# Weight splits held until x is normalised and shared with ScalarE; first head's work spread over 48 blocks; routed rows in two PSUM banks instead of four

**Trace summary.** One profiled execution on the slowest core, in us unless ns is written; L12 is line 12 of the kernel. 1 busy time (PEld: TensorE's weight loads), 2 busy tenths in 40 slices (PEclk: granted clock), 3 DMA queues, 4 the chain that ended last, 5 costly groups with the idle time before them and its releaser, 6 DMA issues.

```text
span 1391.1 us, 41835 instructions
## 1 busy us (share of the span) xinstructions
PE 1318.7 (95%) x17363; PEld 863.9 (62%) x17363; DVE 1209.1 (87%) x2139; ACT 1196.0 (86%) x1912; POOL 1157.6 (83%) x1194
## 2 busy tenths in 40 slices
PE   3898889999999999999999999999999999999997
PEld 1676555666665666666666666666656666666665
DVE  7688889898989888998989898989898899989883
ACT  2776569899899989998899999998999899988986
POOL 5686659898898889897989798988988898979866
PEclk9999999999999999999999999999999999999998
DMA  6000202121111202020203021211212020202101
GB/s 229 1 1 19 61 8 51 26 51 32 44 41 31 51 19 66 17 66 15 70 10 73 2 54 31 49 34 34 50 25 58 18 67 17 65 10 72 32 3 31
DMA packets 38876, 56.82 MB, mean 41 GB/s; under 512 B 9184, under 2 KB 20864, under 8 KB 38016
## 3 DMA queue, kind: packets, MB, share of 16 engines
q1 hardware_dynamic: 38688, 54.16, 15.5%
HBM read 11.01 MB, written 1.05 MB: 9 GB/s over the span
## 4 chain that ended last, share of the span: by engine, by line
PE 53%; POOL 17%; ACT 13%; DVE 11%; issue 5%; DMA 1%; SPq 1%; POOLq 0%; ACTq 0%; DVEq 0%
PE ps_s L682 10%; PE ps_s L683 9%; PE ps_a L479 9%; POOL pl L1299 9%; PE ps_o L710 5%; PE ps_o L709 5%; PE ps_o L707 5%; ACT ph L877 5%; ACT pf L885 3%; ACT ps_s L888 3%; DVE max_p L1030 2%; POOL turn L1279 2%; POOL swapped L1277 2%; PE ps_a L502 2%; POOL qk_lo L1271 1%
## 5 line engine op out<-in xcount | busy, mean ns | idle before, releaser
L1299 POOL TENSOR_TENSOR pl<-pf,ph 128x512 f16<-128x512 f32 x640 | 731.0, 1158 | 141.4 <-ACT pf L885 137.5
L1030 DVE TENSOR_REDUCE max_p<-ps_a 128x1 f32<-128x512 f32 x1024 | 688.9, 683 | 92.7 <-PE ps_a L479 80.4
L877 ACT ACTIVATE ph<-ps_s 128x1024 f16<-128x1024 f32 x512 | 529.9, 1035 | 89.0 <-PE ps_s L683 84.3
L707 PE MATMUL ps_o<-v,ph 128*128 128x65 f16 x4096 | 447.7, 192 | 1.2 <-POOL pl L1299 1.0
L709 PE MATMUL ps_o<-v,ph 128*128 128x64 f16 x4096 | 448.2, 193 | 0.0
L710 PE MATMUL ps_o<-v,pl 128*128 128x65 f16 x4096 | 446.8, 192 | 0.0
L707 PEld LDWEIGHTS ps_o<-v,ph 128*128 128x128 f16 x4096 | 380.4, 96 | 67.0 <-POOL pl L1299 1.8
L709 PEld LDWEIGHTS ps_o<-v,ph 128*128 128x128 f16 x4096 | 376.3, 96 | 69.0 <-issue 0.3
L682 PE MATMUL ps_s<-qm,km 128*128 128x512 f16 x1024 | 387.9, 379 | 11.2 <-DVE pl L1170 9.4
L479 PE MATMUL ps_a<-km,qm 128*128 128x512 f16 x1024 | 388.9, 380 | 5.6 <-DVE max_p L1030 5.2
L683 PE MATMUL ps_s<-qm,km 66*128 66x512 f16 x1024 | 389.7, 381 | 0.0
(11 more groups left out here) (164 smaller groups left out, 1396.5 us busy)
## 6 DMA issues: line engine op xcount, KB each, us to landing
swapped<-turn SPq DMA_DIRECT2D x256, 64.0 KB, 2.1
km<-qk_hi SPq DMA_DIRECT2D x32, 128.0 KB, 2.4
qm<-qk_hi SPq DMA_DIRECT2D x32, 128.0 KB, 2.4
qm<-qk_lo SPq DMA_DIRECT2D x32, 128.0 KB, 2.4
km<-qk_hi SPq DMA_DIRECT2D x64, 64.0 KB, 2.0
qm<-qk_hi SPq DMA_DIRECT2D x16, 256.0 KB, 3.5
km<-qk_lo SPq DMA_DIRECT2D x16, 256.0 KB, 4.1
w_sb<-w SPq DMA_DIRECT2D x2, 1024.0 KB, 6.7
```

The lines of the kernel that those rows point to most:

```text
L707: mm(dst[:, 0:OW], ph[:, L % 4, c], v_sb[a][:, kt, 0:OW], start=(kt == 0 and qt == 0), stop=False, skip_group_check=True)
L877: nc.scalar.activation(ph[:, L % 4, :].rearrange("p (i q) -> p i q", i=2), ps_s[:, L % 2, :, :], ACT.Exp, scale=SCALE)\
L1030: V.tensor_reduce(max_p[:, U % 2, qt, kc:kc + 1], src, AX.X, ALU.max).then_inc(aux_free, 1)
L1299: G.tensor_tensor(pl[:, L % 4, c], pf[:, n % PF, :], ph[:, L % 4, c], ALU.subtract).then_inc(pl_pool, 1)
```

**Starting point.**

| what | before |
|---|---|
| median time | 1392.47 us |
| the profiled execution | 1392.84 us, span 1391.1 us |
| busy: PE, DVE, ACT, POOL | 95%, 87%, 86%, 83% |
| TensorE busy in 0 to 20, 20 to 40, 40 to 60 us | 7.19, 10.65, 16.26 us |
| TensorE busy in 120 to 200 us, in four steps of 20 us | 18.45, 15.27, 18.29, 16.47 us |
| last gate SiLU of the experts on ScalarE | 194.58 us |

**Computes.**

```python
xn = layernorm(x)                                   # x: 2048 x 128
# attention: 16 heads of 64
q, k, v = heads(xn @ w_qkv.T)
q = q * cos + rotate_half(q) * sin + fenc           # fenc = fourier @ w_fproj.T + b_fproj
k = k * cos + rotate_half(k) * sin + fenc
s = (softmax(q @ k.T / 8) @ v) @ w_out.T + b_out
# mixture of experts, 64 experts of 32 hidden units, top 8, and 2 shared experts of 256
probs = softmax(xn @ router_w + router_b)
tw, ti = top_k(probs, 8); tw = tw / sum(tw)
routed = sum_e cw_e * (silu(xn @ w1_e + b1_e) @ w2_e + b2_e)   # cw_e: tw of expert e, or 0
shared = sum_i silu(xn @ sw1_i + sb1_i) @ sw2_i + sb2_i
out = x + s * silu(routed + shared)
```

**Change tried.**

1. GpSimd no longer splits expert weights as they land. It waits until all of x is normalised (`xn_ready`, 4). The high parts of both shared weights and of the routed first layer are made by ScalarE instead.
2. The mixed blocks are 48 (chunks 2 to 4) instead of 32: q/k projections go to blocks 4, 11, 18, 25, v to 7, 14, 21, 28, row maxima from block 22 on. 35 items lie in the blocks instead of 30, so 4 instead of 9 follow behind. The combine weights' splits and the bounds move to other blocks.
3. Routed rows use two banks of `ps_h` (`[:, n % 2, 0]`) instead of four; the other two hold the first head's items and the bounds up to block 40, after which these use `ps_a`. The up product of row n now waits for the weighting of row n-2 instead of n-4.

```diff
-MIXED = 2 * NBR
-PROJ_BLOCK = (1, 5, 9, 13)
-V_BLOCK = (3, 7, 11, 15)
+MIXED = 3 * NBR
+PROJ_BLOCK = (4, 11, 18, 25)
+V_BLOCK = (7, 14, 21, 28)
+MAX_BLOCK = 22
+TURN_BLOCK = 43
...
-    for B in range(NBR + 1, MIXED):
-        room = 1 + (B > NBR and B % 2 == 0)
+    for B in range(MAX_BLOCK, MIXED):
+        room = 1 + (B > 40 and B % 2 == 0)
...
         def aux_bank(k):
-            if k < ONE:
-                return ps_a[:, 0, :]
-            return ps_a[:, (k - 1) % 2 if k < RING else k % 3, :]
+            return ps_h[:, k % 2, 1, :] if k < RING else ps_a[:, k % 3, :]
...
             def up(tc, j, n):
                 if n >= 2:
                     pe.wait_ge(sil_ready, min(n - 1, SHARED))
-                if n >= SHARED + 4:
-                    pe.wait_ge(hid_ready, n - SHARED - 3)
+                if n >= SHARED + 2:
+                    pe.wait_ge(hid_ready, n - SHARED - 1)
                 c = slice(j * P, (j + 1) * P)
                 tok = bass.ts(tc, 512)
-                mm3(hidden(n), w1_hi[:, c], w1_lo[:, c], x_hi[:, tok], x_lo[:, tok]).then_inc(h_ready, 1)
+                mm3(ps_h[:, n % 2, 0, :], w1_hi[:, c], w1_lo[:, c], x_hi[:, tok], x_lo[:, tok]).then_inc(h_ready, 1)
...
         # ScalarE, behind fenc
+            act.wait_ge(ld_w1s, DMA)
+            nc.scalar.activation(w1_hi[:, SH:], w1s_sb[:], ACT.Copy).then_inc(w1_high, 1)
+            act.wait_ge(ld_w2s, DMA)
+            nc.scalar.activation(w2_hi[:, SH:], w2s_sb[:], ACT.Copy).then_inc(w2_high, 1)
...
         # ScalarE, behind rt_sb and ahead of the exponentials
+            act.wait_ge(ld_w1, DMA)
+            nc.scalar.activation(w1_hi[:, 0:SH], w1_sb[:], ACT.Copy).then_inc(w1_high, 1)
...
         # VectorE, first routed chunk
-                if j % 2 == 1 and j < 10:
-                    bound_part(j // 2)
-                if j in (0, 11, 13, 15):
-                    split_cw((0, 11, 13, 15).index(j))
-            for j in range(NBR):
-                weigh(j, SHARED + NBR + j)
-                if j == 7:
-                    keep_gate(0)
+                if j in (1, 2, 3, 5, 6):
+                    bound_part((1, 2, 3, 5, 6).index(j))
+                if j in (0, 8):
+                    split_cw(j // 8)
...
         # VectorE, mixed blocks
-                if B in (0, 2):
+                if B < 4:
                     chunk_scale(B)
-                    chunk_scale(B + 1)
+                if B in (5, 9):
+                    split_cw(2 + B // 9)
...
-                if B - 3 in PROJ_BLOCK:
-                    rope_add(PROJ_BLOCK.index(B - 3))
+                if B - 4 in PROJ_BLOCK:
+                    rope_add(PROJ_BLOCK.index(B - 4))
...
         # GpSimd
-            pool.wait_ge(ld_w1s, DMA)
-            split(w1_hi[:, SH:], w1_lo[:, SH:], w1s_sb[:], w1_high, 1).then_inc(w1_split, 1)
-            pool.wait_ge(ld_w2s, DMA)
-            split(w2_hi[:, SH:], w2_lo[:, SH:], w2s_sb[:], w2_high, 1).then_inc(w2_split, 1)
+            pool.wait_ge(xn_ready, 4)
+            pool.wait_ge(w1_high, 1)
+            G.tensor_tensor(w1_lo[:, SH:], w1s_sb[:], w1_hi[:, SH:].bitcast(F32), ALU.subtract).then_inc(w1_split, 1)
+            pool.wait_ge(w2_high, 1)
+            G.tensor_tensor(w2_lo[:, SH:], w2s_sb[:], w2_hi[:, SH:].bitcast(F32), ALU.subtract).then_inc(w2_split, 1)
             pool.wait_ge(ld_w2, DMA)
-            split(w2_hi[:, 0:SH], w2_lo[:, 0:SH], w2_sb[:], w2_high, 2).then_inc(w2_split, 1)
-            pool.wait_ge(ld_w1, DMA)
-            split(w1_hi[:, 0:SH], w1_lo[:, 0:SH], w1_sb[:], w1_high, 2).then_inc(w1_split, 1)
+            G.tensor_copy(w2_hi[:, 0:SH], w2_sb[:]).then_inc(w2_high, 1)
+            pool.wait_ge(w2_high, 2)
+            G.tensor_tensor(w2_lo[:, 0:SH], w2_sb[:], w2_hi[:, 0:SH].bitcast(F32), ALU.subtract).then_inc(w2_split, 1)
+            pool.wait_ge(w1_high, 2)
+            G.tensor_tensor(w1_lo[:, 0:SH], w1_sb[:], w1_hi[:, 0:SH].bitcast(F32), ALU.subtract).then_inc(w1_split, 1)
```

More of the change, by code:

```diff
@@ L133, in pre_blocks @@
     return at, tiles
-TURN_BLOCK = MIXED - 3
 AT_BLOCK, AFTER = pre_blocks()
@@ L141 @@
 HEAD_DONE = PRE.index(("v", NV - 1)) + 1
[L142 to L145, removed]
+RING = len([it for work in AT_BLOCK[:41] for it in work])
+assert MAX0_BLOCK + 2 < TURN_BLOCK
 MOVED = [PRE.index(("proj", c)) + 1 for c in range(4)]
@@ L329, in aux_bank @@
         def aux_bank(k):
-            if k < ONE:
-                return ps_a[:, 0, :]
-            return ps_a[:, (k - 1) % 2 if k < RING else k % 3, :]
+            return ps_h[:, k % 2, 1, :] if k < RING else ps_a[:, k % 3, :]
         def aux_before(k):
[L337 to L341, removed]
+            if k < RING:
+                return max(k - 1, 0)
+            return k - 2 if k >= RING + 3 else 0
         block = ctx.enter_context(nc.Block())
@@ L464, in aux @@
                 dst = aux_bank(k)
-                if k in (ONE, RING):
-                    pe.wait_ge(gate_done, 2 if k == ONE else 3)
+                if k == RING:
+                    pe.wait_ge(gate_done, 3)
                 if aux_before(k) > 0:
@@ L543, in _ @@
             turn_logits(3)
-            def hidden(n):
-                return ps_h[:, n % 2, n // 2 % 2 if n >= SHARED else 0, :]
             def up(tc, j, n):
@@ L618, in _ @@
                     down(0, j - DOWN, SHARED + j - DOWN)
-            def routed_chunk(t):
-                for j in range(NBR):
[L622 to L638, removed]
+                if j == 8:
+                    pe.wait_ge(bound_ready, 1)
+                    nc.tensor.transpose(ps_h[0:5, 0, 1, 0:P], bound[:, 0:5], eye_sb[:]).then_inc(bound_turned, 1)
+                if j == 11:
+                    pe.wait_ge(const_ready, 5)
+                    pe.wait_ge(bound_diag, 1)
+                    mm(ps_h[:, 1, 1, 0:5], ones[0:5, :], diag[0:5, 0:5], start=True, stop=True).then_inc(bound_spread, 1)
             def mixed_block(B, k):
-                t, j = 1 + B // NBR, B % NBR
+                t, j = B // NBR, B % NBR
                 n = t * NBR + (SHARED + NBR + j)
@@ L658, in mixed_block @@
                 return k + len(work)
-            routed_chunk(0)
             k = 0
@@ L737, in _ @@
                     pe.wait_ge(hid_ready, NQ * NBR - 3 + i)
+                    pe.wait_ge(aux_free, RING)
                     scores(i - 2, 1, 0)
@@ L814, in silu_routed @@
                 act.wait_ge(h_ready, n + 1)
-                bank = ps_h[:, n % 2, n // 2 % 2, :]
+                bank = ps_h[:, n % 2, 0, :]
                 nc.scalar.activation(bank, bank, ACT.Silu, bias=b1_sb[:, j:j + 1]).then_inc(sil_ready, 1)
@@ L863, in _ @@
                         silu_gate(c - 1)
[L864 to L867, removed]
+                    B = (c - 1) * NBR + j
+                    if B - 6 in PROJ_BLOCK:
+                        high_part(PROJ_BLOCK.index(B - 6), 0, True)
+                    if B == V_BLOCK[-1] + 6:
                         high_weights(1)
@@ L1072, in weigh @@
                 dve.wait_ge(low_ready, n - 3)
-                V.tensor_tensor(hid[:, j % 4, :], ps_h[:, n % 2, n // 2 % 2, :], cwx[:, t], ALU.mult).then_inc(hid_ready, 1)
+                V.tensor_tensor(hid[:, j % 4, :], ps_h[:, n % 2, 0, :], cwx[:, t], ALU.mult).then_inc(hid_ready, 1)
             def keep_gate(tc):
@@ L1102, in bound_diagonal @@
                 dve.wait_ge(bound_turned, 1)
-                link(V.tensor_reduce(bound[0:5, 5:6], ps_a[0:5, 0, 0:P], AX.X, ALU.max))
+                link(V.tensor_reduce(bound[0:5, 5:6], ps_h[0:5, 0, 1, 0:P], AX.X, ALU.max))
                 V.tensor_scalar(diag[0:5, 0:5], eye_sb[0:5, 0:5], bound[0:5, 5:6], None, ALU.mult).then_inc(bound_diag, 1)
@@ L1107, in bound_first @@
                 dve.wait_ge(bound_spread, 1)
-                link(V.tensor_copy(bound[:, 8:13], ps_a[:, 0, P:P + 5]))
+                link(V.tensor_copy(bound[:, 8:13], ps_h[:, 1, 1, 0:5]))
                 V.tensor_reduce(bound[:, 7:8], bound[:, 11:13], AX.X, ALU.max)
@@ L1245, in _ @@
             pool.wait_ge(const_ready, 5)
[L1246 to L1249, removed]
-            pool.wait_ge(ld_w1s, DMA)
-            split(w1_hi[:, SH:], w1_lo[:, SH:], w1s_sb[:], w1_high, 1).then_inc(w1_split, 1)
-            pool.wait_ge(ld_w2s, DMA)
-            split(w2_hi[:, SH:], w2_lo[:, SH:], w2s_sb[:], w2_high, 1).then_inc(w2_split, 1)
-            pool.wait_ge(ld_w2, DMA)
-            split(w2_hi[:, 0:SH], w2_lo[:, 0:SH], w2_sb[:], w2_high, 2).then_inc(w2_split, 1)
-            pool.wait_ge(ld_w1, DMA)
-            split(w1_hi[:, 0:SH], w1_lo[:, 0:SH], w1_sb[:], w1_high, 2).then_inc(w1_split, 1)
+            pool.wait_ge(xn_ready, 4)
[3 more added lines that the diff above has]
+            G.tensor_tensor(w2_lo[:, SH:], w2s_sb[:], w2_hi[:, SH:].bitcast(F32), ALU.subtract).then_inc(w2_split, 1)
+            pool.wait_ge(ld_w2, DMA)
+            G.tensor_copy(w2_hi[:, 0:SH], w2_sb[:]).then_inc(w2_high, 1)
[3 more added lines that the diff above has]
```

(9 more changed lines are left out.)

**Predicted.** Normalisation was taken to bound the kernel until 30.2 us, with TensorE busy 108 of 128 us in the routed stage behind it. Sum: 1392.5 - 12.3 (start) - 6 (routed stage) = 1374 us, range 1365 to 1385.

**Effect.** The kernel now needs 0.6% less time.

The changed kernel takes 1383.52 us (median of 4 runs, 1381.11 to 1385.42) against 1392.17 us of the kernel before beside it (1389.96 to 1392.55): ratio 0.994, 95% interval 0.9921 to 0.9959, 8.65 us less.

A forecast was written before the change was run, and what follows sets the result against it.

The forecast's parts named there:

- the start: Before the first shared block: with GpSimd held back, scalings fall from 15.98 to about 3.7 us; net 12.3 us earlier.
- small losses: At the start: ScalarE's routed-weight copy and router casts meeting GpSimd give about 1.5 us back, against 1.5 us gained in small steps.
- the routed stage was to return 6 us net: Routed stage, about 66 to 194.6 us: some 16 us from spreading, less 10 us from two banks; net about 6 us.
- could return some 16 us: Routed stage: spreading work from sixteen rotary blocks, and five fewer leftovers, returns some 16 us of TensorE's waiting.
- 10 us of stalls: Routed rows, two banks: four rotary additions at 1.8 us and four combine-weight splits at 0.8 us stall TensorE, 10 us.
- The strongest rival: Routed blocks: two banks cost 0.3 us in each of 64, 19 us; about 1399 us; chance of slower 0.04.

**Why the prediction was wrong.**

**The outcome.** The kernel took 8.65 us less, where 18.5 were forecast; that 1383.52 us lies just inside the stated 1365 to 1385 us says nothing for the sum. The main cause of the 8.65 us is the hold: with GpSimd's weight splits kept off the normalisation, three high parts made by ScalarE instead, and nothing else changed, the kernel took 1377.94 us against 1391.2, 13.3 us less. The spread over 48 blocks with two banks took 5.6 us of it back (1383.52 against 1377.94). Two waits did that: row maxima placed ahead of the transfers that feed them (with the maxima four blocks later the kernel took 4.4 us less), and two banks in the first two routed chunks (with a third bank there as well it took another 7.5 us less). What the spread itself returned, 6.3 us, did not cover them.

**Right: the start.** The prediction took the scalings at the 0.23 us of the statistics, 3.7 us in all, and let 12.3 us remain after small losses. They took 4.19 us, 0.26 us each; the first SiLU of a shared block started at 30.9 us instead of 43.8, and the first routed weighting ended at 56.38 us instead of 69.12, 12.74 us earlier. With the hold alone taken out of the changed kernel the scalings took 12.24 us again and the kernel 1390.81 us. The Trainium skill, page "SBUF — State Buffer", section "SBUF: two separate sides", says that VectorE, for some kinds of its instructions, and GpSimd share a pair of ports that whichever starts first holds for its whole instruction while the other blocks. The trace without the hold agrees: beside a 4.50 us GpSimd subtraction a single scaling kept VectorE busy for 4.3 us, where one takes 0.23 us with GpSimd idle, and TensorE waited 6.90 us for the next scaled block.

**Wrong: the routed stage was to return 6 us net and cost 5.6.** The step that failed is that spreading the first head's work, with five fewer items left over at the end, "could return some 16 us". It rested on 108 us of TensorE work in a stage of 128, which leaves 20 us of waiting, and on placing most of that waiting in the sixteen blocks that held the rotary work. In the trace of the kernel before TensorE was busy for 113.90 of 126.15 us: 12.3 us of idle time in all. Of these 4.3 lay in the sixteen blocks with the rotary work and 6.5 in the stretch behind them, most of it in one wait of a row maximum for its bank (total, times, longest; 35 to 215 us):

```profile
PE ps_a L479 <- DVE max_p L1030: 5.2, 3, 4.6
```

With both new waits taken away as far as was tried (maxima four blocks later, three banks for the first 33 rows) the kernel took 1371.64 us. That is 6.3 us below the hold alone: what the spread was worth here, in place of 16, with 3.9 us of waits for weightings still in it. The profiles of these two kernels agree: the routed stage takes 115.46 us instead of 122.03, of which 4.6 us are idle time of TensorE (9.6 down to 5.0) and 2.0 us are busy time, as the granted clock rose from 0.95 and 0.96 in the third and fourth stretch to 1.00.

**Left out: the transfers ahead of the maxima.** The prediction put these at nothing: it had no term for them. The maxima of block 22 need the second quarter of queries and keys. Its low part comes from GpSimd four blocks behind TensorE, and four transfers follow it. The changed kernel's timeline shows that part, the issues and TensorE at the wait:

```profile
125.78 1.16 POOL L1251 TENSOR_TENSOR qk_lo<-turn,qk_hi 128x512 f16<-128x512 f32 x1
...
126.97 1.13 SPq L370 DMA_DIRECT2D km<-qk_hi  x2
128.14 0.60 SPq L373 DMA_DIRECT2D qm<-qk_hi  x1
128.78 0.60 SPq L373 DMA_DIRECT2D qm<-qk_lo  x1
...
127.89 0.40 PE L453 MATMUL ps_h<-x_lo,w_hi 128*128 128x512 f32 x1
131.26 0.38 PE L474 MATMUL ps_h<-km,qm 128*128 128x512 f16 x1 [2.97 <-DMA qm<-qk_lo]
```

TensorE works in order, so the down and up products behind the maximum stood still too. With the first maxima at block 26 no such wait was left and the kernel took 1379.11 us, 4.4 us less.

**Right in kind, near in size: two banks.** The prediction counted 10 us of stalls, from VectorE detours over about 1.3 us, 1.8 us for each rotary addition. The trace showed 9.9 us of waits, but not the same ones: three rotary additions cost 5.6 us, two combine-weight splits 2.5, and the bounds with the split of the head's weights behind them, which the prediction did not count, 1.8; the fourth rotary addition cost none. That the total came out is in part luck. This is one of the waits, a rotary addition of 1.83 and 1.64 us between two weightings, and the up product that waited 2.11 us behind it:

```profile
113.74 0.69 DVE L1058 TENSOR_TENSOR hid<-ps_h,cwx 128x512 f32<-128x512 f32 x1 [0.37 <-ACT ps_h L801]
114.35 1.83 DVE L1048 TENSOR_TENSOR swapped<-swapped,fenc 128x512 f32<-128x512 f32 x1
116.21 1.64 DVE L1050 TENSOR_TENSOR turn<-turn,swapped 128x512 f32<-128x512 f32 x1
...
118.60 0.60 PE L451 MATMUL ps_h<-x_hi,w_hi 128*128 128x512 f32 x1 [2.11 <-DVE hid L1058]
```

The detours look long for the same reason as the scalings were: they meet GpSimd's subtractions. That is read from the trace; no run took GpSimd away there. The combine-weight split is the same two instructions each time; here the first came while GpSimd was idle (56.30 to 57.61 us), the second beside its low parts (busy to 69.81 and from 70.09 to 71.37 us), and the up product behind it waited 1.92 us:

```profile
56.30 0.42 DVE L995 CAST cw<-cwx 128x512 fp32r<-128x512 f32 x1
56.75 0.69 DVE L997 TENSOR_TENSOR cw<-cwx,cw 64x512 fp32r<-64x512 f32 x1
...
68.54 1.56 DVE L995 CAST cw<-cwx 128x512 fp32r<-128x512 f32 x1
70.13 1.79 DVE L997 TENSOR_TENSOR cw<-cwx,cw 64x512 fp32r<-64x512 f32 x1
```

The one rotary addition of the changed kernel that ran with GpSimd idle, at 132.28 us, took 0.68 and 0.69 us, and no up product waited behind it.

With later maxima in place, three banks for the first 33 rows returned 7.5 us. The waiting is the larger part of it: in the first two chunks TensorE's idle time fell from 5.9 to 0.6 us (57.10 - 51.22, and 49.67 - 49.07). Its busy time fell by 2.1 us, and a stretch at a mean granted clock of 0.94 was gone; whether the banks did that part is not shown.

**The sum.** Start -13.3, spread -6.3, banks +7.5, maxima +4.4: -7.7 us against -8.65 measured. The rest, 1 us, is what the kernel before differed between the runs (1392.17 and 1391.2 us). The terms are differences between one kernel and the next, so that they add up is no proof of any of them. Against the forecast, the start gave 1.0 us more than its 12.3 and the banks cost 2.5 less than their 10; the spread gave 9.7 less than its 16, and the maxima cost 4.4 that were not counted.

**The strongest rival** that the prediction named, 0.3 us more in each of 64 blocks, with a time of about 1399 us, did not come: TensorE waited for a weighting at seven up products, not at all of them. That time also left out the 16 us of the spread.

**What to carry to other kernels.**

Before work is spread to fill an engine's idle time, measure that idle time in the stage itself, and see where it lies: here it was 12.3 us, not 20, and more of it lay behind the crowded blocks than in them. For each item given to an in-order engine, count back to the transfer and the trailing engine that feed it, because a late operand holds everything behind it. Buffers given up must still cover the longest detour of the engine that frees them, and that detour is to be priced beside whatever runs next to it: here two instructions took 1.1 us alone and 3.4 us beside GpSimd. Where the order leaves slack later, as in the old placement, fewer banks cost almost nothing.

**What the runs showed that was not expected.**

- Seven waits for a bank, 7.0 us in the list, cost 1.3 us or nothing when two banks were combined with the old placement (1379.22 against 1377.94 us): they took the place of later waits. With the new placement, taking 4.8 us of the same wait away (8.7 down to 3.9) was worth 7.5.
- Taking a wait away moved it. With three banks throughout, the first two chunks gained 8.4 us and the kernel nothing (1384.38 us): 5.5 us of waits for the single bank of the items came up, and TensorE waited 4.5 instead of 3.0 us for the moved queries.
- The clock fell behind some waits and not behind others. From 108.7 to 116.1 us the changed kernel's matmuls of 512 columns started 0.23 us apart; behind the wait that ended at 118.60 us, 0.43 us, at the lower of the two levels (1.2 GHz), until 122.3 us. In the first chunk the changed kernel and the one with later maxima did the same work with the same waits (3.5 us for weightings), yet the mean granted clock was 1.00 in one and 0.94 in the other, and the chunk took 27.10 and 28.57 us. The changed kernel's second and third chunk had mean granted clocks of 0.94 and 0.91; with later maxima and three banks all four chunks had 1.00.
